# Layer 0 of a two-layer kernel: the second norm's root ahead of the masked queries, both normalisings in halves

## What was changed

In the loop of layer 0: on GpSimd the second norm's root goes from step 2 to step 1, and the masking of the queries from step 1 to step 3 (for the groups after the first), each behind that step's send. On ScalarE the second norm's four operations go from step 3, ahead of the exponential, to two in step 2 and two in step 3, behind the exponentials; the first norm's from step 6, ahead of the exponential, to two in step 5 and two in step 6, behind them. On VectorE the first norm's moments go from step 4 to step 2, and the division of the heads by their floor from step 3 to step 4.

```diff
                     if t == -1 and k == 1:
                         rsqrt(0, 1)
-                    if 0 <= f < NG and k == 1:
+                    if 0 <= q < NG and k == 1:
+                        rsqrt(1, q)
+                    if 0 <= f < NG and k == (1 if t < 0 else 3):
                         masked_queries(f)
-                    if 0 <= q < NG and k == 2:
-                        rsqrt(1, q)
...
-            def normalise(i, g, src, dst, ready):
+            def normalise(i, g, src, dst, ready, part=slice(0, G)):
                 act.wait_ge(ln_rstd[i].sem, ln_rstd[i].at(g))
-                for b in range(G):
+                for b in range(G)[part]:
...
-                last.then_inc(ready.sem, 1)
+                if part.stop == G:
+                    last.then_inc(ready.sem, 1)
+
+            HALVES = [slice(0, G // 2), slice(G // 2, G)]
...
                     elif k == 3:
-                        if 0 <= q < NG:
-                            normalise1(q)
...
                     elif k == 6:
                         if 0 <= t < NG:
                             head_outputs(t, 2)
-                        if 2 <= n < NG:
-                            normalise0(n)
...
                     if 0 <= U + 1 < SLOTS * NG:
                         decayed(U + 1)
+                    if 0 <= q < NG and k in (2, 3):
+                        normalise1(q, HALVES[k - 2])
...
+                    if 2 <= n < NG and k in (5, 6):
+                        normalise0(n, HALVES[k - 5])
...
+            def divide_heads(g):
+                gn.link(v.tensor_tensor(hn, hs[g % 2][:, :, 0:D0], wide(sm[:, 2, :]), ALU.mult))
...
-                    gn.link(v.tensor_tensor(hn, h[:, :, 0:D0], wide(sm[:, 2, :]), ALU.mult))
...
+                    if k == 2 and 2 <= n < NG:
+                        moments0(n)
...
                     if k == 4:
-                        if 2 <= n < NG:
-                            moments0(n)
                         if 0 <= p < NG:
+                            divide_heads(p)
                             head_norm(p, 1)
...
             head_norm(NG - 1, 0)
+            divide_heads(NG - 1)
             head_norm(NG - 1, 1)
```

More of the change, by code:

```diff
@@ L764, in weights_high, with normalise0 @@
                 sc.activation(w_hi[w][:], w_s[w], ACT.Copy, scale=(D1 ** -0.5, 1.0, 1.0)[w]).then_inc(split_high, 1)
-            def normalise(i, g, src, dst, ready):
+            def normalise(i, g, src, dst, ready, part=slice(0, G)):
                 act.wait_ge(ln_rstd[i].sem, ln_rstd[i].at(g))
-                for b in range(G):
+                for b in range(G)[part]:
                     last = sc.activation(dst[:, b, :], src[:, b, :], ACT.Identity, bias=nbias[i][:, b:b + 1],
                                          scale=rstd[i][:, b:b + 1])
-                last.then_inc(ready.sem, 1)
-            def normalise0(g):
+                if part.stop == G:
+                    last.then_inc(ready.sem, 1)
+            HALVES = [slice(0, G // 2), slice(G // 2, G)]
+            def normalise0(g, part=slice(0, G)):
                 act.wait_ge(xh_turned.sem, xh_turned.at(g - 1))
-                normalise(0, g, x0[g % 4], xh, xh_ready)
+                normalise(0, g, x0[g % 4], xh, xh_ready, part)
             def queries(g):
@@ L850, in head_rstd, with normalise1 @@
                 sc.activation(sm[:, 7, :], sm[:, 6, :], ACT.Exp, scale=-0.5).then_inc(gn_root.sem, 1)
-            def normalise1(g):
+            def normalise1(g, part=slice(0, G)):
                 act.wait_ge(xh2_turned.sem, xh2_turned.at(g - 2))
                 act.wait_ge(sent[g % 3].sem, sent[g % 3].at(g // 3 - 1))
-                normalise(1, g, x1[:, g], xh2[g % 3], xh2_ready)
+                normalise(1, g, x1[:, g], xh2[g % 3], xh2_ready, part)
             def tokens2(g):
```

## The program it belongs to

```python
def _layernorm(x, axis=-1, eps=1e-05):
    m = jnp.mean(x, axis=axis, keepdims=True)
    v = jnp.var(x, axis=axis, keepdims=True)
    return (x - m) / jnp.sqrt(v + eps)

# _L0_xattn_ref(q = layernorm(x), k = v = context)
D = jnp.exp(Dtilde - max_d)                       # decay of the gates, causal
Ctilde = jnp.einsum('bhid,bhjd->bhij', qh, kh) * D / TAU
maxit = jnp.maximum(jnp.abs(jnp.sum(Ctilde, axis=-1, keepdims=True)), jnp.exp(-max_d))
Htilde = jnp.einsum('bhij,bhjd->bhid', Ctilde, vh) / (maxit + 1e-06)
x = Htilde.transpose(0, 2, 1, 3).reshape(bs * seq, HEADS, HEAD_DIM)
xn = (x - mean) / jnp.sqrt(var + 1e-05)           # norm of each head
out = xn.reshape(bs * seq, DIM) * gn_w + gn_b
...
x = x + _L0_xattn_ref(_layernorm(x, axis=-1), ctx_1024, ctx_1024, ...)   # first norm
x = x + _L0_ffn_ref(_layernorm(x, axis=-1), ...)                         # second norm, then the experts
```

## Where the time went without the edit

| what | value |
|---|---|
| time, median of 3 runs (lowest, highest) | 910.97 us (907.53, 912.07) |
| the profiled execution: time, span | 906.61 us, 904.7 us |
| mean granted TensorE clock | 0.896 |
| busy in the span: PE, DVE, ACT, POOL | 833.5, 611.2, 581.2, 458.6 us |
| 130.10 to 158.40 us (one group of layer 0): PE, DVE, ACT, POOL busy | 25.49, 21.86, 15.69, 18.86 of 28.30 us |
| granted clock in that stretch | 0.62 |

### Its profile

One profiled execution on the slowest core, in us unless ns is written; L12 is line 12 of the kernel. 1 busy time (PEld: TensorE's weight loads), 2 busy tenths in 40 slices (PEclk: granted clock), 3 DMA queues, 4 the chain that ended last, 5 costly groups with the idle time before them and its releaser, 6 DMA issues.

```text
span 904.7 us, 18830 instructions
## 1 busy us (share of the span) xinstructions
PE 833.5 (92%) x6221; PEld 605.8 (67%) x6221; DVE 611.2 (68%) x1531; ACT 581.2 (64%) x1868; POOL 458.6 (51%) x503
## 2 busy tenths in 40 slices
PE   3999898978399899997989999999999999999996
PEld 3545444533277588886767777777777777777773
DVE  4477877786777376664667667666677666766674
ACT  4656645544367576675566776867777667777664
POOL 5343657755432245562657456374573664733341
PEclk9965856565589999998999999999999999999999
DMA  7210111000357356542000000100100101000000
GB/s 198 87 47 13 42 42 33 21 21 21 91 185 225 107 145 190 163 143 67 17 10 16 4 17 7 31 18 2 39 10 5 43 4 34 16 1 13 1 13 24
DMA packets 51521, 49.03 MB, mean 54 GB/s; under 512 B 8273, under 2 KB 37985, under 8 KB 51425
## 3 DMA queue, kind: packets, MB, share of 16 engines
q1 hardware_dynamic: 47328, 39.44, 14.6%
q0 software_dynamic: 4096, 8.40, 3.2%
HBM read 31.04 MB, written 16.78 MB: 53 GB/s over the span
## 4 chain that ended last, share of the span: by engine, by line
PE 77%; DVE 10%; issue 6%; POOL 4%; ACT 2%; DMA 0%; DVEq 0%; ACTq 0%; POOLq 0%
PE bank L1697 12%; PE bank L1691 8%; PE pair L1961 8%; PE bank L2036 7%; PE bank L1693 7%; PE bank L1692 7%; PE bank L2051 6%; PE pair L1761 3%; PE bank L1751 2%; PE pair L1691 2%; PE pair L1692 2%; PE pair L1693 2%; DVE fzone L1549 2%; PE bank L2010 2%; PE bank L1772 2%
## 5 line engine op out<-in xcount | busy, mean ns | idle before, releaser
L1043 ACT ACTIVATE fzone<-pair,fzone 128x128 f32<-128x128 f32 x512 | 181.9, 383 | 84.2 <-DVE fzone L1534 84.2
L694 POOL TENSOR_TENSOR fzone<-fzone 128x512 f32<-128x512 f32 x128 | 133.1, 1041 | 148.3 <-DVE fzone L1539 147.6
L1697 PE MATMUL bank<-ident,fzone 128*128 128x128 f32 x884 | 145.8, 291 | 18.5 <-ACT fzone L769 7.8
L1697 PEld LDWEIGHTS bank<-ident,fzone 128*128 128x128 f32 x884 | 108.5, 148 | 56.3 <-issue 22.9
L603 POOL DMA_INDIRECT routed<-fzone,idx x64 | 65.7, 1027 | 96.4 <-issue 88.0
L1043 ACT ACTIVATION_READ_ACCUMULATOR fzone<-pair,fzone 128x1 f32 x512 | 114.3, 223 | 0.0
L1544 DVE COPY fzone<-bank 128x512 f32<-128x512 f32 x128 | 88.4, 691 | 28.6 <-PE bank L1697 27.7
L1483 DVE SCALAR_TENSOR_TENSOR rzone<-bank,rzone 128x512 fp32r<-128x512 f32 x92 | 63.4, 691 | 47.4 <-ACT rzone L954 46.6
L1534 DVE TENSOR_REDUCE fzone<-pair 128x4 f32<-128x512 f32 x128 | 82.4, 685 | 18.4 <-PE pair L1961 18.3
L664 POOL DMA_INDIRECT fzone<-yout,gidx x64 | 62.9, 984 | 58.3 <-issue 40.9
L954 ACT ACTIVATE rzone<-bank 128x512 fp32r<-128x512 f32 x92 | 55.0, 598 | 47.9 <-PE bank L1693 47.7
(11 more groups left out here) (303 smaller groups left out, 1874.7 us busy)
## 6 DMA issues: line engine op xcount, KB each, us to landing
fzone<-in_L_ffn_w_dram SPq DMA_DIRECT2D x46, 256.0 KB, 3.0
fzone<-routed SPq DMA_DIRECT2D x23, 256.0 KB, 3.9
yout<-fzone SPq DMA_DIRECT2D x23, 256.0 KB, 4.0
routed<-fzone SPq DMA_DIRECT2D x17, 256.0 KB, 3.2
fzone<-in_ctx_dram SPq DMA_DIRECT2D x16, 256.0 KB, 3.0
fzone<-in_x_dram SPq DMA_DIRECT2D x8, 256.0 KB, 3.0
out_dram<-fzone SPq DMA_DIRECT2D x7, 256.0 KB, 2.4
routed<-fzone,idx POOLq DMA_INDIRECT x64, 2.3
```

Source lines behind the costliest of these rows:

```text
L694: gp.tensor_tensor(pr[Q % 4], pr[Q % 4], pm[Q % 4][:, 2, :].unsqueeze(2).to_broadcast([P, HQ, P]), ALU.mult).then_inc(p_ready.sem, 1)
L1043: last = sc.activation(pr[Q % 4][:, c, :], ABANK[i][:, P * c:P * c + P], ACT.Exp, bias=m[:, 0, c:c + 1], accum_out=m[:, 1, c:c + 1])
L1697: last = pe.transpose(dst[:, P * b:P * b + P], src[:, b, :], ident[:])
```

## Forecast, written ahead of the run

Layer 0 was taken as bound by hand-overs between engines, no engine full, period about 28.3 us. About 0.9 us per group over six groups gives 5 to 6, less about 1 for sends: 911 - 4.5, about 906.5 us; 8 in 10 between 898 and 914.

## On the chip

The edit cost 1.2% of the run time.

The changed kernel took 921.76 us (median of 7 runs, 917.04 to 924.12), the kernel before 910.97 us (7 runs, 903.55 to 916.47). The ratio is 1.0122, 95% interval 1.0078 to 1.0166: slower by about 11 us. Medians here are over all runs, while a ratio leaves out slow runs, those more than 1.5% above the fastest of their kernel, which takes away 11 of the 31 runs of before beside the first four experiments (median of the other 20: 908.9 us). The profiled execution of the changed kernel took 923.74 us with a span of 921.9 us, 17.2 us above the span of before.

A forecast was written before the change was run, and what follows sets the result against it.

The forecast's parts named there:

- about 1 us for GpSimd's sends, which the wait for the moments pushes back: Layer 0, GpSimd: about 1 us taken off the six groups' gain of 5 to 6 us for delayed sends.
- The wait itself: GpSimd would reach the second norm's root near 150.1 us and wait for moments that end at 152.10 on VectorE.
- The root earlier by 1.1 us per group: GpSimd's second-norm root would end near 154.1 us instead of about 155.2, winning 1.1 us per group.
- the 8.7 us that the prediction started from: ScalarE's idle time for GpSimd's root, in eight waits, while GpSimd masks the queries first.
- The moments ahead of a weighing: VectorE: first norm's moments, about 1.2 us, push the weighing back; the division, 0.69 us, moving later gives some back.
- The halves behind the exponentials: ScalarE: normalising operations stood ahead of an exponential; after the change the exponential would no longer stand behind them.
- The strongest way to the other side: Moments ahead of a weighing and GpSimd idle 2 us each lengthen periods 1 us beyond the gain: 917 us; slower given 0.14.

The follow-up runs named there:

- the first four experiments: Changed kernel with moments put back, 920.3 us; kernel before with moments alone moved, 915.16, or GpSimd's order alone changed, 921.08; changed kernel with wait filled, 921.42.

## Afterwards

### Why the prediction was wrong

It forecast 906.5 us, a gain of 4.5 us; the kernel took 921.76 us, ratio 1.0122 (1.0078 to 1.0166).

**The main cause is the order of GpSimd, which the prediction held for the gain.** With nothing but that order put back, the changed kernel took 915.08 us (911.89 to 916.79): 6.7 of the 11 us are gone. The kernel before with that order alone took 921.08 us, and with the order and the moments' move and nothing else 923.75 us, as slow as the whole change. In all four pairs of kernels that differ in the order alone, the new order is the slower, by 4.9 to 10.3 us (medians, each taken against the runs of the kernel before beside it). GpSimd works through one list, and from about 93 us on, when it also sends tokens, that list paces the residual of each group. The root brought forward comes to a place where the moments are not there yet: 3.31, 0.84, 1.57 and 0.46 us of waiting in four groups of the changed kernel, 0.3 us in all with the order put back. What used to fill that time, the masking and a send, comes after it, and against the kernel with the order put back the residuals fall behind by 3.3 us in the third group and 8.7 us in the seventh.

With the order alone changed, the lateness reaches the other engines by the first norm's root, which stands in the same list: it started 3.6 us later in the third period, ScalarE waited 3.18 us for it and TensorE 1.97 us for ScalarE. In the changed kernel the route is seen only in part. There TensorE's units start within 0.7 us of those of the kernel with the order put back up to 151 us, and are 7.1 us late at 209 us; between lie a period without any unit at full clock, where the other trace has three, one with three such units, where the other has six, and waits of 1.02 and 0.53 us for VectorE's choice of experts, which the other trace has not. Which of these brings on the others is not shown.

**The step that failed** was the term "about 1 us for GpSimd's sends, which the wait for the moments pushes back". The wait itself was foreseen, with about 2 us for a group, and taken for nearly free. The order that brings it cost 6.7 us in all, the root's gain already taken off. The trace of before gave a warning: in the chain that ended last, from 109 to 155 us, no engine but GpSimd appears, so time added to its list there could be expected to add to the period (start us, us, what):

```profile
144.50 1.13 POOL x L596
...
145.78 1.01 POOL routed L603
146.80 2.14 issue
...
149.15 0.96 POOL routed L603
150.14 1.57 POOL fzone L573
```

**The root earlier by 1.1 us per group: right as measured from the residual, and worth nothing.** Measured from the residual, the root started 8.6 us after it in the mean of five groups before and 7.3 us after it now, 1.3 us less. ScalarE's waits for that root fell from 8.5 to 6.0 us. But the residual itself came later, and so did the first norm's root, for which ScalarE now waits 2.4 us (0.2 before); TensorE's wait behind ScalarE stayed at 7.5 us (7.8 before). Of the 8.7 us that the prediction started from, 2.9 us (two waits, at 227 and 240 us) lie behind the loop, where the order was not changed.

**The moments ahead of a weighing: the direction right, the size and the route not.** The prediction priced the push at about 1 us of VectorE's time, partly given back by the division. With the moments alone moved the kernel took 915.16 us beside 910.8 us, ratio 1.0077 (1.0039 to 1.0116). The route is TensorE's clock in the first period. In the profiled execution of the changed kernel five waits of 0.82 us, one in each of five periods, each came a few units into a stretch of full clock, and half clock followed. In the first period the granted clock was 1.00 from 26 to 33 us and 0.50 from 34 to 50 us. With the first wait filled by two matmuls of no use the clock was 1.00 through that stretch and the first residual came at 63.85 us, not 70.13. Two more traces with the moments moved have the wait of 0.82 us at 33.0 us and half clock behind it, with first residuals at 69.14 and 69.24 us; two with the moments in their old place and TensorE as early at full clock have 61.54 and 61.56 us. Each trace is one execution: over its runs the filled kernel took 921.42 us, and the filling is no cure. In the later periods the wait costs nothing that shows: from the first residual to the seventh the kernel with the moments alone moved took 159.9 us, and the kernel before 160.7 us. The times of the runs fit that: of 70 runs of the kernel before, 40 are shorter than the shortest of 20 with the moments moved and GpSimd's order as before (911.89 us), while the longest are alike (918.32 and 918.01 us). That those 40 are executions with an early full clock is not shown. The page "TensorE: Matmul & The Clock Gate" of the Trainium skill, section "What's actually happening", says that the clock has two states and is set by how busy the engine has lately been. The trace agrees on the two levels, 1.00 and 0.50.

**The halves behind the exponentials** were to keep the exponential from waiting. On top of the moments' move they and the division changed nothing: 915.08 us with them, 915.16 us without. With the order and the moments as before they cost 0.58% (1.0016 to 1.0101), 915.17 us beside 910.6 us; why they do so there was not tried. The one trace of that kernel loses nothing behind the first residual.

**The strongest way to the other side** was named rightly, moments ahead of a weighing and GpSimd idle for its root, 917 us. The forecast held it for a side case, because the sum took the push of the sends as 1 us.

The parts do not add. All eight combinations of the three were measured; by medians, each against the runs of the kernel before beside it, the moments alone cost 4.4 us, the order alone 10.3, halves with division alone 4.6; the moments with the order 12.0, the order with halves and division 9.5, the moments with halves and division 3.3, and all together 10.8 us. Only the order costs in every setting; the other two cost alone, and where another part is there they cost at most 1.7 us or gain as little, which is within the spread of the runs.

How the order's share divides between the root and the masking stays open for the time of the kernel: the masking alone moved gave 917.92 us, ratio 1.0054 (1.0003 to 1.0106), with new waits of TensorE of 2.8 us. The traces put most of it on the root. From the first residual to the seventh the kernel with the masking alone moved took 162.1 us, before 160.7 us, and with the root moved as well 169.5 us. That execution of the masking alone (919.0 us) lost most of its time ahead of the first residual, which came at 70.43 us (before 61.54).

### What to carry to other kernels

On an engine that works through its list in order and is the pace of the loop, moving a step ahead pays only if its input is already there. Set the time at which the input is written beside the time at which the engine would come to it; a wait there is paid by everything behind it, here sends, masking and residual. And where TensorE moves between half and full clock, price a new wait by the clock of the stretch behind it: 0.82 us of waiting cost some 6 us in the first period of one execution, and nothing that shows in later ones. To compare single traces, leave out a start that differs from run to run.

### What was not expected of the hardware

Kernels with the same TensorE instructions up to 30 us ran at two speeds there. In the changed kernel's trace the decay matmuls fell from 0.79 to 0.49 us at 27.96 us; with the moments alone moved they were still at 0.79 us at 36.24 us. The first residual came accordingly at 61.5 us in two profiles whose first period the change does not touch, and at 70.4 to 73.8 us in three others in which the moments stand where they did. So a difference of 8.6 us in the first group, as large as the one between the two main traces, can come from this alone, though not there, since both of them reach 0.49 to 0.50 us by 28 us. The shares above are taken from medians of runs. The page "TensorE: Matmul & The Clock Gate" of the Trainium skill says in the section "What's actually happening" that the number of slow matmuls at a kernel's start varies from run to run; these traces agree.

The granted clock's column read 1.00 in the stretch from 26 to 40 us in which those matmuls took 0.79 us, where elsewhere at 1.00 they take 0.49 to 0.51 us. The duration of one known matmul was the better clock. The same page of the Trainium skill, section "Seeing it yourself", warns that the recorded clock events can be unreliable; this trace agrees.
